# q and k in two 12-bit float32r pieces, with max and score matmuls on 64-row halves of TensorE

## The diff under test

q and k are now stored as two pieces in float32r (4 bytes each, against 2), and three products instead of six make a score: 48 rows, or 57 with the cross product, plus two for the maximum. Each operand is loaded twice, into the lower and the upper 64 rows of its tile. Matmuls of consecutive max chunks, and those of the two column halves of a score step, go to alternate halves of TensorE's rows. The mask of the diagonal takes two matmuls of 64 rows instead of one of 128. TensorE's order is by single steps. The preparation has one subtraction per tile in place of three operations. The tile w2 of the experts no longer stays in the chip's memory through attention; it is loaded at the start of each expert stage. The rows for the maximum are written to both halves, in eight copies instead of four.

```diff
-Q_PIECE = [0, 0, 0, 1, 1, 2]
-K_PIECE = [0, 1, 2, 0, 1, 0]
+Q_PIECE = [0, 0, 1]
+K_PIECE = [0, 1, 0]
+ROWS = P // 2
...
-        PC = [sb(f"PC{tag}{i}", [P, 3, G], BF16, st) for i in range(NPC)]
+        PC = [sb(f"PC{tag}{i}", [P, NPIECE, G], F32R, st) for i in range(NPC)]
...
-                dve.wait_ge(s["p1_ready"], 2 * i * NI + k + 1)
-                dve.wait_ge(s["p2_ready"], 2 * i * NI + (par * NI if first or n == 1 else k - 1) + 1)
-                nc.vector.tensor_tensor(R[k % 2][0:rows, :], Y[k % 2][0:rows, :], PC[k % NPC][0:rows, 0, :],
-                                        ALU.subtract).then_inc(s["r_ready"], 1)
-            def last_piece(n):
...
+                nc.vector.tensor_tensor(PC[k % NPC][0:rows, 1, :], Y[k % 2][0:rows, :], PC[k % NPC][0:rows, 0, :],
                                         ALU.subtract).then_inc(s["p2_ready"], 1)
...
-            def middle(n):
...
-                nc.scalar.copy(PC[k % NPC][0:rows, 1, :], R[k % 2][0:rows, :]).then_inc(s["p1_ready"], 1)
...
-    NR = 6 * HD + (6 * C3 if extra else 0)
+    NR = 3 * HD + (3 * C3 if extra else 0)
...
-        QS = [sb(f"QS{tag}{i}", [P, S], BF16, st) for i in range(NB)]
-        KS = [sb(f"KS{tag}{i}", [P, S], BF16, st) for i in range(NB)]
+        QS = [sb(f"QS{tag}{i}", [P, S], F32R, st) for i in range(NB)]
+        KS = [sb(f"KS{tag}{i}", [P, S], F32R, st) for i in range(NB)]
...
+                for g in range(2):
+                    for n, piece in enumerate(pieces):
+                        src = scratch[side][bass.ds(b, 1), piece:piece + 1, bass.ds(h * HD, HD), :]
+                        row = ROWS * g + n * HD
+                        sp.dma_start(dst[buf][row:row + HD, :].bitcast(F32), src.rearrange("b k r t -> (b k r) t"))\
+                            .then_inc(loaded[buf], 16)
...
+                g = j % 2
+                rows, part = slice(ROWS * g, ROWS * g + NR), slice(ROWS * g, ROWS * (g + 1))
+                last = nc.tensor.matmul(MP[bank][:, 0:w], QS[buf][rows, qt * P:(qt + 1) * P],
+                                        KS[buf][rows, c * G:c * G + w], start=True, stop=not diag)
                 if diag:
-                    last = nc.tensor.matmul(MP[bank][:, w - P:w], big["identB"][:, :], big["maskQ"][:, :],
-                                            start=False, stop=True)
-                last.then_inc(s["max_ready"], 1)
+                    for a in range(2):
+                        last = nc.tensor.matmul(MP[bank][:, w - P:w], big["halvesI"][part, a, :],
+                                                big["halvesQ"][part, a, :], start=False, stop=a == 1)
+                last.then_inc(max_ready[g], 1)
...
-                        last = nc.tensor.matmul(SP_[x % 2][:, a:z], KS[buf][0:NR + NM, kt * P:(kt + 1) * P],
-                                                QS[buf][0:NR + NM, q:q + z - a], start=True, stop=not here)
+                        rows, part = slice(ROWS * c, ROWS * c + NR + NM), slice(ROWS * c, ROWS * (c + 1))
+                        last[c] = nc.tensor.matmul(SP_[x % 2][:, a:z], KS[buf][rows, kt * P:(kt + 1) * P],
+                                                   QS[buf][rows, q:q + z - a], start=True, stop=not here)
...
-                    half = (len(mp) + 1) // 2
-                    for du, j in mp[:half]:
-                        maxima(u + du, us + du, v, j)
-                    scores(u, us, 2 * p)
-                    scores(u, us, 2 * p + 1)
-                    for du, j in mp[half:]:
-                        maxima(u + du, us + du, v, j)
-                    if p:
-                        values(u, us, 2 * p - 2)
-                        values(u, us, 2 * p - 1)
...
+                    cut = [round(len(mp) * n / 4) for n in range(5)]
+                    for n in range(2):
+                        x = 2 * p + n
+                        for du, j in mp[cut[2 * n]:cut[2 * n + 1]]:
+                            maxima(u + du, us + du, v, j)
+                        scores(u, us, x)
+                        for du, j in mp[cut[2 * n + 1]:cut[2 * n + 2]]:
+                            maxima(u + du, us + du, v, j)
+                        if x:
+                            values(u, us, x - 1)
+                        elif not is_first(u):
+                            values(u - 1, us - 1, NS - 1)
```

More of the change, by code:

```diff
@@ L9 @@
 BF16 = mybir.dt.bfloat16
+F32R = mybir.dt.float32r
 ALU = mybir.AluOpType
@@ L38 @@
 LOWEST = -3e38
[L42 to L45 removed]
+NPIECE = 2
+Q_PIECE = [0, 0, 1]
+K_PIECE = [0, 1, 0]
+ROWS = P // 2
 NB = 3
@@ L76, in build @@
         for side in "qk":
-            scratch[side] = nc.dram_tensor(f"{side}_pieces", [B, 3, D, S], BF16, kind="Internal").ap()
-            scratch[side + "x"] = nc.dram_tensor(f"{side}x_pieces", [B, 3, XR, S], BF16, kind="Internal").ap()
+            scratch[side] = nc.dram_tensor(f"{side}_pieces", [B, NPIECE, D, S], F32, kind="Internal").ap()
+            scratch[side + "x"] = nc.dram_tensor(f"{side}x_pieces", [B, NPIECE, XR, S], F32, kind="Internal").ap()
         turned_w = nc.dram_tensor("turned_w", [2, P, KD, 4 * D], F32, kind="Internal").ap()
@@ L107, in build @@
             maskQ=sb("maskQ", [P, P], BF16),
+            halvesI=sb("halvesI", [P, 2, P], BF16),
+            halvesK=sb("halvesK", [P, 2, P], BF16),
+            halvesQ=sb("halvesQ", [P, 2, P], BF16),
             before=sb("before", [P, P], BF16),
@@ L120, in build @@
         w1_blocks = big["w1"][:, 0:NE, :, :].rearrange("p e k h -> p (e k) h")
-        w2_blocks = big["w2"][:, 0:NE, :, :].rearrange("p e k d -> p (e k) d")
         w1_given = io["L0_ffn_rw1"].rearrange("e (k p) h -> p (e k) h", p=P)
-        w2_given = io["L0_ffn_rw2"].rearrange("e (k p) d -> p (e k) d", p=P)
-        assert NE * KD == TURNS + 1 and NE * HT == 2 * (TURNS + 1)
+        assert NE * KD == TURNS + 1
         def load_blocks(pool, n):
             pool.dma_start(w1_blocks[:, bass.ds(n, 1), :], w1_given[:, bass.ds(n, 1), :]).then_inc(ffn_loaded, 16)
-            pool.dma_start(w2_blocks[:, bass.ds(2 * n, 2), :], w2_given[:, bass.ds(2 * n, 2), :]).then_inc(ffn_loaded, 16)
         def side_loads(pool, turn):
@@ L227, in _ @@
                 sp.dma_start(X3[:, g * GT:(g + 1) * GT, :], x_view[:, g * GT:(g + 1) * GT, :]).then_inc(x_loaded, 16)
+            sp.wait_ge(ident_made, 2)
+            sp.wait_ge(masks_made, 3)
+            for whole, halves in (("identB", "halvesI"), ("maskK", "halvesK"), ("maskQ", "halvesQ")):
+                for g in range(2):
+                    for a in range(2):
+                        sp.dma_start(big[halves][ROWS * g:ROWS * (g + 1), a, :], big[whole][ROWS * a:ROWS * (a + 1), :])\
+                            .then_inc(halved, 16)
             sp.wait_ge(turned_out, 8)
@@ L232, in _ @@
             sp.wait_ge(kept, 32)
+            sp.wait_ge(halved, 16 * 12)
             sp.wait_ge(x_loaded, 16 * NG)
@@ L597, in _ @@
                         rows = XR
-                    sp.dma_start(dst.rearrange("b k r t -> r (b k) t"), PC[k % NPC][0:rows, :, :]).then_inc(stored[k % NPC], 16)
+                    sp.dma_start(dst.rearrange("b k r t -> r (b k) t"), PC[k % NPC][0:rows, :, :].bitcast(F32)).then_inc(stored[k % NPC], 16)
             for n in range(NPC):
@@ L655, in units @@
     NS, NC, PAIRS = len(steps), len(chunks), len(at)
-    assert NS % 2 == 0 and BODY % NB == 0 and BODY * NS % NP == 0 and BODY * NC % BANKS == 0
+    assert NC % 2 == 0 and NS % 2 == 0 and BODY % NB == 0 and BODY * NS % NP == 0 and BODY * NC % BANKS == 0
     H1 = sum(1 for x in steps if x[0] == order[0])
@@ L675, in units @@
         nm = [sb(f"nm{tag}{i}", [P, 8], F32, st) for i in range(2)]
-        nmp = [sb(f"nmp{tag}{i}", [P, 32], BF16, st) for i in range(2)]
-        nmT = [sb(f"nmT{tag}{i}", [P, 32], BF16, st) for i in range(2)]
+        nmp = [sb(f"nmp{tag}{i}", [P, 32], F32R, st) for i in range(2)]
+        nmT = [sb(f"nmT{tag}{i}", [P, 32], F32, st) for i in range(2)]
         SP_ = [pb(f"S{tag}{i}", [P, HALF], st) for i in range(2)]
@@ L681, in units @@
         s = {n: sem(f"{n}{tag}") for n in (
-            "ones_made", "vh_preset", "mx_preset", "vh_ready", "scores_ready", "exp_done", "max_ready", "max_read",
+            "ones_made", "vh_preset", "mx_preset", "vh_ready", "exp_done", "max_read",
             "pv_done", "o_copied", "o_stored", "bias_added")}
+        scores_ready = [sem(f"scores_ready{tag}{i}") for i in range(2)]
+        max_ready = [sem(f"max_ready{tag}{i}") for i in range(2)]
         nm_link = [sem(f"nm_link{tag}{i}") for i in range(2)]
@@ L687, in units @@
         loaded = [sem(f"qk_loaded{tag}{i}") for i in range(NB)]
-        nload = 12 + (6 if extra else 0)
+        nload = 12 + (12 if extra else 0)
         block = st.enter_context(nc.Block())
@@ L717, in _ @@
             for i in range(NB):
-                pool.memset(KS[i][96:, :], 1.0).then_inc(s["ones_made"], 1)
+                for g in range(2):
```

(92 more changed lines are left out.)

63 lines of the change are left out of this document (23 added, 40 removed).

## The computation

```python
x = x + attn_a(layernorm(x))   # causal; scores = (q * 0.25) @ k.T, softmax, @ v, projection
x = x + ffn(layernorm(x))      # shared expert + top 2 of 8 experts, 256 -> 512 -> 256
x = x + attn_b(layernorm(x))   # scores = q @ k.T + q_stp @ cross(k3, v3).T  (3 more columns per head)
x = x + ffn(layernorm(x))
```

## Where the time went without the edit

| | before |
|---|---|
| time, median of three runs | 4121.78 us |
| profiled execution: its own time | 4121.99 us |
| its span | 4120.5 us |
| TensorE matmul busy | 3683.7 us (89%) |
| TensorE weight load busy | 1862.4 us (45%) |
| VectorE busy | 2798.1 us (68%) |
| ScalarE busy | 2011.7 us (49%) |
| value matmuls (L877) of the causal attention, first to last start | 208.5 to 1134.6 us |
| value matmuls (L877) of the second attention, first to last start | 1983.9 to 3491.7 us |
| mean granted TensorE clock | 0.945 of full |

### Profiler output for the unedited kernel

One profiled execution on the slowest core, in us unless ns is written; L12 is line 12 of the kernel. 1 busy time (PEld: TensorE's weight loads), 2 busy tenths in 40 slices (PEclk: granted clock), 3 DMA queues, 4 the chain that ended last, 5 costly groups with the idle time before them and its releaser, 6 DMA issues. The chain is left out here.

```text
span 4120.5 us, 84183 instructions
## 1 busy us (share of the span) xinstructions
PE 3683.7 (89%) x26160; PEld 1862.4 (45%) x26161; DVE 2798.1 (68%) x5184; ACT 2011.7 (49%) x2781; POOL 377.3 (9%) x485
## 2 busy tenths in 40 slices
PE   5799999999947899977999999999999998478998
PEld 3344445454434566533333333333333332345665
DVE  4587878787683222465898889888988986932223
ACT  3355656565502233155566666666666665012331
POOL 0100000000204100500000000000000002050005
PEclk7799999999968999988899999999999999799999
DMA  4412111212021211223011100001100000222114
GB/s 143 123 47 64 58 54 57 66 56 65 19 84 59 70 61 61 84 93 94 22 27 32 28 25 25 25 27 33 27 25 25 25 25 14 77 72 64 61 62 128
DMA packets 181130, 227.50 MB, mean 55 GB/s; under 512 B 46385, under 2 KB 145466, under 8 KB 180506
## 3 DMA queue, kind: packets, MB, share of 16 engines
q1 hardware_dynamic: 155112, 169.19, 13.7%
q0 software_dynamic: 17776, 52.84, 4.0%
q10 hardware_dynamic: 7874, 0.57, 0.1%
HBM read 125.88 MB, written 96.08 MB: 54 GB/s over the span
## 5 line engine op out<-in xcount | busy, mean ns | idle before, releaser
L950 DVE TENSOR_REDUCE mxB<-MB 128x1 f32<-128x512 f32 x2048 | 1304.2, 684 | 176.3 <-PE MB L821 165.0
L924 ACT ACTIVATE PRB<-SB 128x1024 f32<-128x1024 f32 x1024 | 992.2, 1021 | 538.5 <-PE SB L845 538.4
L950 DVE TENSOR_REDUCE mxA<-MA 128x1 f32<-128x512 f32 (+3 forms) x1280 | 708.2, 604 | 185.0 <-PE MA L821 104.9
L924 ACT ACTIVATE PRA<-SA 128x1024 f32<-128x1024 f32 (+1 forms) x576 | 531.3, 974 | 394.1 <-PE SA L845 223.7
L821 PE MATMUL MB<-KSB,QSB 114*128 114x512 bf16 x2048 | 647.3, 391 | 61.2 <-issue 27.4
L877 PE MATMUL OB<-PRB,VhB 128*32 128x256 f32 x8192 | 553.8, 388 | 0.0
L845 PE MATMUL SB<-QSB,KSB 116*128 116x512 bf16 x2048 | 534.8, 383 | 5.2 <-DMA QSB<-nmTB 4.6
L821 PE MATMUL MA<-KSA,QSA 96*128 96x512 bf16 (+3 forms) x1280 | 369.2, 359 | 68.6 <-DVE mxA L950 33.9
L821 PEld LDWEIGHTS MB<-KSB,QSB 114*128 114x128 bf16 x2048 | 166.6, 98 | 438.2 <-DVE mxB L950 237.8
L877 PEld LDWEIGHTS OB<-PRB,VhB 128*32 128x32 f32 x8192 | 214.9, 109 | 304.5 <-issue 209.5
L877 PE MATMUL OA<-PRA,VhA 128*32 128x256 f32 (+1 forms) x5376 | 338.3, 345 | 0.0
(11 more groups left out here) (293 smaller groups left out, 3837.7 us busy)
## 6 DMA issues: line engine op xcount, KB each, us to landing
QSA<-q_pieces SPq DMA_DIRECT2D x192, 64.0 KB, 2.2
KSA<-k_pieces SPq DMA_DIRECT2D x192, 64.0 KB, 2.2
QSB<-q_pieces SPq DMA_DIRECT2D x192, 64.0 KB
KSB<-k_pieces SPq DMA_DIRECT2D x192, 64.0 KB
slots_in<-zeros POOLq DMA_DIRECT2D x15, 640.0 KB, 5.3
XN_allA<-slots_in SPq DMA_DIRECT2D x72, 128.0 KB, 2.0
slots_out<-XN_allA SPq DMA_DIRECT2D x72, 128.0 KB, 1.7
XN_allB<-slots_in SPq DMA_DIRECT2D x72, 128.0 KB, 2.0
```

What stands on the lines that cost most here:

```text
L924: nc.scalar.activation(PR[(us * NS + x) % NP][:, lo:], SP_[x % 2][:, lo:], ACT.Exp)\
L950: nc.vector.tensor_reduce(mx[us % NB][:, qt, c:c + 1], MP[(us * NC + j) % BANKS][:, 0:w], AX.X, ALU.max)\
```

## Expected

VectorE was to become the limit of both attention loops, with floors of 1353 and 757 us. Three quarters of 155 and 169 us, 116 and 127, together 243, off 4122 gave about 3880 us, range 3780 to 4180.

## Measured

The edit cost 10.3% of the run time.

| | after |
|---|---|
| time, median of four runs | 4558.45 us (4507.96 to 4561.08) |
| kernel before, four runs beside it | 4124.62 us (4118.69 to 4135.86) |
| ratio after to before | 1.1029, 95% interval 1.0967 to 1.1092: slower |
| profiled execution: its span | 4559.3 us |
| TensorE matmul busy | 4058.8 us (89%) |

The 439 us between the two spans come from one place. The causal loop is 460 us longer, the second loop 43 us shorter, the stretch ahead of the first loop 8 us and that between the loops 14 us longer, the last stretch the same within 1 us.

A forecast was written before the change was run, and what follows sets the result against it.

The forecast's parts named there:

- Float32r costs a column what bf16 costs: Max and score matmuls of both attention loops: a float32r column was assumed to cost the same as a bf16 column.
- The halves overlap: Second attention: the two 64-row halves run side by side, cutting 1.84 us of max and score matmuls to 0.92 or 1.4.
- the step thought least sure: The float32r matmul cost, called the unmeasured term; plain f32 takes 0.47 us for 512 columns, bf16 0.21.
- The rival, that float32r costs as much as plain f32: Attention loops: a pair takes 2.9 to 3.8 us, kernel about 4500 us; chance of any slower result 0.21.
- VectorE becomes the limit: Attention loops: TensorE needs 1.9 to 2.4 us per pair, VectorE 2.59, giving loop floors of 1353 and 757 us.
- the preparation's 20 us: Preparation loses two piece operations of three, perhaps 20 us; later w2 loading and eight row copies may give 20 back.
- 116 us off that loop: Second attention loop: three quarters of the 155 us between its 1508 us span and VectorE's floor of 1353.
- 127 us off the causal loop: Causal attention loop: three quarters of the 169 us between its 926 us span and VectorE's floor of 757.
- The doubled diagonal masks stay off the path: Attention: the doubled diagonal masks, like the doubled loads, were taken to add no time.
- The preparation and the later load of w2 cancel: Outside the loops: perhaps 20 us saved in preparation, 20 possibly given back by later w2 loading and eight row copies.

## Looking back

### Why the prediction was wrong

The main cause of the measured outcome is TensorE's clock in the causal attention. The change made that loop 460 us longer (926 to 1386 us), more than the 439 us by which the whole span grew, and its granted clock fell from 0.99 to 0.59: for 1131 us of it TensorE ran at the lower of its two levels, 1.2 GHz, against 21 us before. With the clock brought back by nothing but fourteen more rows in each matmul, the same matmuls took 961 us and the kernel 4143 us. That explains the loss of time. That nothing was gained either, even at the full clock, has two further causes, given below: the doubled masks, and a gain in the second loop of little more than a third of what was summed.

- **Float32r costs a column what bf16 costs: right. The halves overlap: in part.** This was the step thought least sure. With all causal matmuls on one half, float32r matmuls of 512 columns followed each other every 0.43 us at the lower level; halved for the full clock that is 0.21 us (an estimate), what bf16 takes. In the second attention two matmuls start together and the next two 0.34 us later, so four take 0.68 us where four bf16 ones took 0.87. The forecast gave 0.92 to 1.4 us per pair of steps for maxima and scores; 1.36 was measured, near its upper end. The rival, that float32r costs as much as plain f32 (0.47 us for 512 columns), did not happen, although the time ended on its side. Where the rest of the 0.34 us goes was not separated; the records of the first two matmuls, which come behind a wait, are 0.1 us longer than those of the next two (0.50 and 0.49 against 0.40). The Trainium skill (TensorE: Matmul & The Clock Gate, "The mechanism") says that a weight load overlaps a matmul in flight only where their row groups differ. These traces do not agree: with all causal matmuls on one half, a weight load of 0.33 us ran under a matmul on the same rows, so that rule does not explain the 0.34 us.
- **VectorE becomes the limit: right in the regular steps of the second loop, but the gain was mis-sized.** A pair of regular steps fell from 2.84 to 2.50 us. A whole unit at the full clock, 16 pairs, fell only by 1.8 us, from 45.8 us, about 58 us in 32 units. Some steps of each unit last 1.5 to 2.2 us and not 1.25. In part TensorE waits there for the copies of the maximum rows, 32 us in that loop where it had not waited for them before; the forecast had the eight copies in place of four among the preparation's 20 us and nothing for them in the loops. VectorE is busy for 41.2 of the 44 us. The forecast took 116 us off that loop and 43 came off. It also ran at the lower clock level for 106 us instead of 48, where a step takes 2.17 instead of 1.25 us: 58 us more at that level cost about 58 x (1 - 1.25/2.17) = 25 us.
- **127 us off the causal loop: this is the step that failed.** The sum costed half-array matmuls at the full clock, and nothing in it asked whether the clock would stay. Instead of -127 the term was +460. Each of the six falls in that loop came within 2 us after TensorE had waited 0.86 to 0.88 us for VectorE at the start of a unit. The kernel before has such waits too, and its clock fell only at waits of 2.6 us and more. Idle time does not explain that the level then stayed low: in the 300 us from 924 us TensorE was busy for 299, and once in it the loop stayed low for up to 314 us on end.
- **What took the clock.** It needs two parts of the change together. With the old order by pairs and 48 rows the loop ran at 0.92 and took 968 us; with the new order and 62 rows, at 0.97 and 961 us. The doubled masks add to it: without them the clock was 0.75 and the loop 1061 us. With all its matmuls on one half the loop stayed at 0.50 but for its last 8 us, 2047 us in all. In the other attention, 48 rows instead of 57 took its time at the lower level from 106 to 337 us and the loop from 1465 to 1552 us. The runs that change the rows, and the one that uses one half alone, point the same way, that a loop in which fewer of the array's rows work at a time holds the full clock less well; why the order by pairs held it with 48 rows is open, and what exactly the chip measures was not found. Causes that these runs rule out are DMA traffic (the run with more rows has more of it, a share of 0.50 against 0.30) and float32r alone (all runs have it). Whether float32r has a part in it is open, as no run had bf16 pieces on halves, and so is whether the loop would keep the clock without the wait at the start of each unit.
- **The doubled diagonal masks stay off the path: wrong.** With 62 rows, leaving them out took the causal loop from 961 to 881 us. They run behind their score matmul on one half. With them the loop is no faster at the full clock than before the change: 961 against 926 us, or 29.0 against 28.5 us for a unit at 1.00. So even without the loss of clock the kernel took 4143 us and not 3880.
- **The preparation and the later load of w2 cancel: nearly.** The stretches outside the loops grew by 22 us in all, 8 ahead of the causal loop and 14 between the loops, where nothing had been expected on balance.

The Trainium skill (TensorE: Matmul & The Clock Gate, "What's actually happening") says that the gate goes by how busy TensorE has been recently. By the profile's busy time this case's traces do not agree: 99% busy gave 0.59 in one loop and 94% gave 0.96 in the next, and a loop that was busy for 2043 of 2047 us stayed at 0.50.

### What to carry to other kernels

A cheaper matmul is worth its saving only while TensorE keeps its full clock, and a profile that shows the engine busy does not promise that: read the granted clock stage by stage before and after, not its mean over the kernel. Where pieces become narrow enough for halves of the array, fill the rows (here fourteen rows of a fourth product, in rows that were free, took a loop from 1386 to 961 us) and try more than one order of the matmuls (here the older one alone gave 968 us). Take the gain from a whole unit and not from its most regular pair of steps: 1.8 us and not 5.4 here. Small correction matmuls that double when the array is split, such as masks, have to be in the sum: 80 us here.

### What the runs showed of the hardware

- The granted clock stayed at its lower level for 2039 us on end while TensorE was busy for all but 4 us of its loop, and two loops of much the same matmuls (48 and 57 rows) sat at 0.59 and 0.96.
- A wait of TensorE of 0.86 to 0.88 us was followed by a fall of the clock in six of nine cases in the causal loop of the changed kernel, and in none where the same wait was 0.85 to 0.95 us long in the kernel before.
- Behind a wait and with both halves in use, a float32r matmul of 57 rows by 512 columns follows another on the same half after 0.34 us at the full clock and 0.60 us at the lower one (2469.58 to 2470.18). With one half alone in use, 512 columns took 0.43 us at the lower one. A plain f32 matmul of 128 rows took 0.47 us at the full clock.
- Both the kernel before and the one after show the second loop fall to the lower level for 3 to 7 us every 136 to 144 us (before, from 2447 us on). Each of these falls lies at a pause of TensorE of 2.8 to 3.8 us in every third unit, in which it waited for nothing that the profile shows; all nine pauses of the kernel after are followed by a fall, and seven of the nine before. One of each, from TensorE's timelines, before and after:

```profile
3018.24 1.03 PE L821 MATMUL MB<-KSB,QSB 114*128 114x512 bf16 x2 [3.18 <-issue]
...
3054.60 0.78 PE L808 MATMUL MB<-KSB,QSB 57*128 57x512 f32 x1 [3.53 <-issue]
```
